# One-core mixer and experts kernel: convolution folding, down projection, table loads and PE's waits rearranged

### What does this kernel compute?

```python
x = L0_attn_hidden_states                       # (2, 1024, 128)
x = x + _layernorm(attn(_layernorm(x)))
x = x + _layernorm(ffn(_layernorm(x)))

# attn: projections with a causal 4-tap convolution per channel, then a delta rule in chunks of 32
q = silu(_causal_dwconv(h @ w_q, conv_q_w)); k = ...; v = ...
beta = sigmoid(h @ w_b)
...                                             # triangular solve per chunk, scan over chunks
firs = [_causal_dwconv(v, f) for f in (fir1, fir3, fir7, fir15, fir31)]
streams = firs + [delta_out, v]
hmid = gelu([h, mean |streams|] @ gate_w1 + gate_b1)
wts = softplus(hmid @ gate_w2 + gate_b2) + 0.02 # normalised over the seven streams
o = rmsnorm(sum of streams * wts) * norm_w;  return o @ w_o

# ffn: 16 experts of 64 hidden units, 2 chosen for each token, and a shared expert of 128
cw = top-2 of softmax(h @ Wg.T)
z = einsum('te,teh,ehd->td', cw, u * silu(g), W2);  return z + shared(h)
```

### What was edited?

It does the following:

- The taps are folded into the projections' weights on DVE alone: the taps are loaded as rows broadcast over the partitions, and one elementwise product for each of v, k and q makes `wtap`. The weights have semaphores of their own; PE's transposes and matmuls ahead of the first tile are gone, but for the router's transpose, which comes after the first transposes of x.
- The experts' down projection has tokens as its output's rows: four matmuls of 128 x 128 x 128 in the place of one with 512 columns. The copy of the sum on ACT and four transposes a tile are gone.
- x's row statistics are made for tiles 1 to 3 together.
- ACT evaluates one element with a function ahead of the place where that function's table is next needed.
- `keep_warm` issues products of the identity into a bank of PSUM that nobody reads: 180 of them, 103 in the first two tiles and as tile 2 begins, 77 in the last tile.
- The sequences of PE, ACT and DVE are permuted.

```diff
-        diag = ffn[:, 0:3, :].rearrange("p i (t n) -> p i t n", t=4)
+        convrow = ffn[:, 0:3, :]
...
+        proj = [(convrow[:, i, :], w.rearrange("c k -> (c k)").partition_broadcast(128)) for i, w in ((2, conv_v), (1, conv_k), (0, conv_q))]
...
+            def tables_of(function):
+
+                c = spare[0]
+                spare[0] += 1
+                eng.activation(aspare[:, c:c + 1], one[:, :], function)
...
-            def z_features(k):
-                eng.wait_ge(s["z_ps"], (PAIRS + 1) * (k + 1))
-                eng.activation(zT[:, :], bank(7), ACT.Copy).then_inc(s["zT_ready"], 1)
...
+            eng.wait_ge(w_proj, W_PROJ)
+            for i in (2, 1, 0):
+                V.tensor_tensor(wtap[:, i, :, :], wraw[:, i, :].unsqueeze(1).to_broadcast([128, 4, 128]),
+                                convrow[:, i, :].rearrange("p (c t) -> p t c", t=4), ALU.mult).then_inc(wtap_ready, 1)
...
-            for i in range(3):
-                for t in range(4):
-                    last = V.tensor_scalar(diag[:, i, t, :], ident, convw[:, i, t:t + 1], None, ALU.mult)
...
-            next_norm(1, 0)
-            next_norm(1, 1)
-            next_norm(2, 0)
-            next_norm(2, 1)
-            next_norm(3, 0)
             values_back(0)
+            rest_norm(0)
+            rest_norm(1)
+            betas_back(0)
+            inverse_norms(0)
             late_weights()
-            betas_back(0)
             centre_down()
-            inverse_norms(0)
             normalise(0)
...
-            for i in range(3):
-                T.transpose(bank(0)[:, 128 * i:128 * i + 128], wraw[:, i, :], ident)
-            T.transpose(bank(0)[:, 384:400], wg_raw[:, :], cst[0:E, 0:E]).then_inc(wprep_pe, 1)
-            eng.wait_ge(wprep, 2)
-            for i in range(3):
-                mm(bank(1 + i), wrawT[:, i, :], diag[:, i, :, :].rearrange("p t n -> p (t n)")).then_inc(wprep_pe, 1)
-            eng.wait_ge(wprep, 5)
...
-                mm(bank(7), w2[:, j - 1, :] if j else ws2[:, :], hT[:, ((PAIRS + 1) * k + j) % 2, :],
-                   start=j == 0, stop=j == PAIRS).then_inc(s["z_ps"], 1)
-
-            def expert_tokens(k):
-                eng.wait_ge(s["zT_ready"], k + 1)
-                transposes(4, lambda a: zT[:, 128 * a:128 * a + 128]).then_inc(s["yo_ps"], 1)
+                for a in range(A):
+                    t = mm(bank(7)[:, 128 * a:128 * a + 128], hT[:, ((PAIRS + 1) * k + j) % 2, 128 * a:128 * a + 128],
+                           w2[:, j - 1, :] if j else ws2[:, :], start=j == 0 and a == 0, stop=j == PAIRS and a == A - 1)
+                t.then_inc(s["z_ps"], 1)
+
+            def keep_warm(n, times):
+
+                for _ in range(times):
+                    mm(bank(n)[:, 0:128], ident, ident)
...
             norm_rows(0)
-            fir(0, 0, 0, 2)
-            fir(0, 0, 2, 4)
+            keep_warm(5, 32)
             grams(0, 0)
             grams(0, 1)
+            fir(0, 0, 0, 2)
+            level(0, 0)
...
             logits(3)
+            expert_weights(2, 6)
+            keep_warm(1, 3)
             expert_gate(2, 7)
             expert_up(2, 7)
-            expert_down(2, 5)
-            logits(3)
+            expert_down(2, 6)
+            keep_warm(1, 2)
             expert_weights(2, 7)
-            expert_down(2, 6)
+            keep_warm(1, 27)
             expert_gate(2, 8)
+            keep_warm(1, 3)
+            expert_weights(2, 8)
+            keep_warm(1, 3)
+            mixed_transposes(3)
             expert_up(2, 8)
+            output_projection(3)
             expert_down(2, 7)
-            expert_weights(2, 8)
             expert_down(2, 8)
-            expert_tokens(2)
-            mixed_transposes(3)
-            output_projection(3)
+            keep_warm(1, 28)
             x2_transposes(3)
+            keep_warm(1, 3)
             router(3)
```

More of the change, by code:

```diff
@@ L306, in build @@
             h_ready      an expert's hidden layer
-            z_ps         an expert's part of the sum
-            zT_ready     the sum in SBUF
-            yo_ps        ... token-major, in PSUM
+            z_ps         an expert's part of the sum, token-major
             y_ready      the tile's result
@@ L365, in _ @@
             with nc.allow_non_contiguous_dma("weights, once"):
+                for dst, src in proj:
+                    eng.dma_start(dst, src).then_inc(w_proj, 16)
+                eng.dma_start(cst[:, :], consts[:, 0:C_HEAD]).then_inc(w_cst, 16)
                 for dst, src in early:
@@ L613, in _ @@
             y_squares(0)
+            tokens_to_features(2)
+            x_norm(3)
             x1_norm(0)
+            tables_of(ACT.Silu)
+            values(2)
             x2_features(0)
+            values_by_phase(2)
+            silu_and_square(2, 0)
+            tables_of(ACT.Exp)
             router_exp(0)
-            tokens_to_features(2)
+            tables_of(ACT.Silu)
             expert(0, 0)
-            x_norm(3)
+            betas(2)
+            expert(0, 1)
+            silu_and_square(2, 1)
             scan_u(1, 0)
-            values(2)
-            values_by_phase(2)
+            expert(0, 2)
             scan_u(1, 1)
-            silu_and_square(2, 0)
             scan_u(1, 2)
-            betas(2)
-            silu_and_square(2, 1)
+            expert(0, 3)
             scan_u(1, 3)
-            expert(0, 1)
             scan_u(1, 4)
             norms_back(2)
-            expert(0, 2)
             scan_u(1, 5)
+            expert(0, 4)
             scan_u(1, 6)
-            expert(0, 3)
+            expert(0, 5)
             scan_u(1, 7)
-            expert(0, 4)
             scan_out(1)
@@ L640, in _ @@
             gate_statistics(1)
+            tables_of(ACT.Gelu)
             gate(1, 0)
             gate(1, 1)
+            tables_of(ACT.Silu)
+            expert(0, 6)
+            tables_of(ACT.Ln)
             softplus(1)
-            expert(0, 5)
+            tables_of(ACT.Silu)
+            expert(0, 7)
             fir_out(2, 0)
+            mix_square(1)
             fir_out(2, 1)
-            mix_square(1)
-            expert(0, 6)
             fir_out(2, 2)
+            fir_out(2, 3)
@@ L666, in _ @@
+            tables_of(ACT.Exp)
+            router_exp(1)
+            yo_squares(0)
+            tables_of(ACT.Silu)
+            expert(1, 0)
+            scan_u(2, 0)
+            betas(3)
+            expert(1, 1)
+            silu_and_square(3, 1)
+            scan_u(2, 1)
+            expert(1, 2)
             scan_u(2, 2)
-            silu_and_square(3, 0)
             scan_u(2, 3)
-            betas(3)
+            expert(1, 3)
             scan_u(2, 4)
-            silu_and_square(3, 1)
+            expert(1, 4)
@@ L687, in _ @@
+            expert(1, 7)
             fir_out(3, 0)
[L688 removed]
+            fir_out(3, 1)
             mix_square(2)
[L690 to L691 removed]
             fir_out(3, 2)
+            fir_out(3, 3)
+            v_stream(3)
             o_features(2)
[L694 removed]
             y_squares(2)
[L696 removed]
             expert(1, 8)
[L698 removed]
             x1_norm(2)
             x2_features(2)
+            tables_of(ACT.Exp)
@@ L708, in _ @@
             scan_u(3, 1)
+            scan_u(3, 2)
             expert(2, 3)
-            scan_u(3, 2)
             scan_u(3, 3)
+            scan_u(3, 4)
             expert(2, 4)
-            scan_u(3, 4)
             scan_u(3, 5)
             scan_u(3, 6)
-            expert(2, 5)
             scan_u(3, 7)
@@ L719, in _ @@
             delta_stream(3)
-            expert(2, 6)
+            expert(2, 5)
             gate_statistics(3)
+            tables_of(ACT.Gelu)
             gate(3, 0)
             gate(3, 1)
+            tables_of(ACT.Silu)
+            expert(2, 6)
+            tables_of(ACT.Ln)
+            softplus(3)
+            tables_of(ACT.Silu)
             expert(2, 7)
-            softplus(3)
+            mix_square(3)
             expert(2, 8)
-            mix_square(3)
-            z_features(2)
-            yo_squares(2)
             o_features(3)
             y_squares(3)
+            yo_squares(2)
             x1_norm(3)
             x2_features(3)
+            tables_of(ACT.Exp)
             router_exp(3)
+            tables_of(ACT.Silu)
             expert(3, 0)
@@ L1117, in _ @@
             level(1, 2)
+            level(1, 3)
+            level(1, 4)
             logits_out(0)
+            level(1, 5)
             mix_weights(0)
@@ L1122, in _ @@
             mix_streams(0, 2)
-            level(1, 3)
+            level(1, 6)
             mix_norm(0)
-            level(1, 4)
-            level(1, 5)
+            level(1, 7)
+            level(1, 8)
+            level(1, 9)
             statistics(1, 0)
-            statistics(1, 1)
-            level(1, 6)
             residual(0, 0)
             residual(0, 1)
-            level(1, 7)
-            level(1, 8)
+            statistics(1, 1)
             statistics(1, 2)
```

(207 more changed lines are left out.)

547 lines of the change are left out of this document (244 added, 303 removed).

### Where does the old version spend its time?

How to read it: one execution, slowest core, us unless ns; L and a number is a source line. 1 busy time by engine, 2 the same in 40 slices (tenths; PEclk the granted TensorE clock), 3 DMA queues, 4 the chain that set the end, 5 groups by cost and what they waited for, 6 DMA issues and landing times.

```text
span 478.9 us, 15017 instructions
## 1 busy us (share of the span) xinstructions
PE 387.8 (81%) x6702; PEld 235.9 (49%) x6702; DVE 293.7 (61%) x923; ACT 162.0 (34%) x314; POOL 6.9 (1%) x13
## 2 busy tenths in 40 slices
PE   0897878978945699997997999989869999334992
PEld 0346864565934445644763455557445444023330
DVE  5673785136498914746888724678888432874543
ACT  2250103304621543065233432743331229233211
POOL 1000000000010000000010000000100000000000
PEclk9895898967886599898998999999997999755997
DMA  8870000600000033000000150000000000000000
GB/s 262 184 145 14 3 6 3 133 3 3 4 0 3 0 78 59 4 3 2 1 1 1 48 112 3 3 1 2 1 1 26 3 3 2 0 22 0 1 0 23
DMA packets 22104, 13.95 MB, mean 29 GB/s; under 512 B 7132, under 2 KB 20552, under 8 KB 21912
## 3 DMA queue, kind: packets, MB, share of 16 engines
q1 hardware_dynamic: 20968, 11.74, 10.9%
q10 hardware_dynamic: 1072, 1.25, 0.9%
HBM read 10.84 MB, written 2.15 MB: 27 GB/s over the span
## 4 chain that ended last, share of the span: by engine, by line
PE 62%; DVE 25%; ACT 7%; issue 4%; DMA 1%; ACTq 0%; DVEq 0%
PE PS L1350 47%; PE PS L1365 12%; PE PS L1371 3%; DVE SM L965 2%; DVE rs L770 2%; DVE rs L768 2%; DVE rs L769 2%; DVE x_all L797 1%; ACT x2n L451 1%; ACT L539 1%; DVE S L920 1%; ACT ysq L445 1%; DVE st L775 1%; DVE XV L906 1%; DMA x_all<-L_attn_hidden_states 1%
## 5 line engine op out<-in xcount | busy, mean ns | idle before, releaser
L1350 PE MATMUL PS<-x2T,w 128*128 128x512 f32 x128 | 70.5, 644 | 1.9 <-DVE ffn L1036 1.9
L1350 PE MATMUL PS<-xnT,wtap 128*128 128x512 f32 x96 | 49.7, 649 | 1.4 <-ACT xnT L427 1.4
L1365 PE MATMUL PS<-XV,sq 32*32 32x64 f32 (+1 forms) x2560 | 42.3, 221 | 10.5 <-DVE sq L909 8.9
L1365 PEld LDWEIGHTS PS<-XV,sq 32*32 32x32 f32 x2560 | 37.1, 115 | 21.7 <-DVE sq L909 12.4
L1350 PEld LDWEIGHTS PS<-toep,v 128*128 128x128 f32 (+1 forms) x288 | 38.7, 204 | 6.9 <-issue 4.8
L1350 PE MATMUL PS<-toep,v 128*128 128x128 f32 (+2 forms) x288 | 41.4, 293 | 0.0
L1350 PE MATMUL PS<-ffn,w 128*128 128x512 f32 x64 | 36.2, 665 | 6.3 <-DVE ffn L1050 6.3
L564 ACT ACTIVATE ffn<-PS 128x512 f32<-128x512 f32 x36 | 21.5, 597 | 44.5 <-PE PS L1350 41.6
L1050 DVE TENSOR_TENSOR ffn<-ffn,PS 128x512 f32<-128x512 f32 x36 | 24.6, 682 | 14.1 <-PE PS L1350 13.9
L500 ACT ACTIVATE u<-PS 128x64 f32<-128x64 f32 x32 | 7.2, 224 | 72.6 <-PE PS L1365 72.6
L920 DVE TENSOR_TENSOR S<-S,PS 128x64 f32<-128x64 f32 x32 | 6.9, 216 | 38.7 <-PE PS L1365 38.4
(11 more groups left out here) (184 smaller groups left out, 633.1 us busy)
## 6 DMA issues: line engine op xcount, KB each, us to landing
v<-v_phases SPq DMA_DIRECT2D x16, 288.0 KB, 4.8
x_all<-L_attn_hidden_states ACTq DMA_DIRECT2D x8, 128.0 KB, 5.6
toep<-fir_matrix SPq DMA_DIRECT2D x1, 1024.0 KB, 7.4
w<-L_ffn_W SPq DMA_DIRECT2D x4, 256.0 KB
v_phases<-vP SPq DMA_DIRECT2D x4, 256.0 KB, 2.7
out<-x_all SPq DMA_DIRECT2D x8, 128.0 KB, 2.0
toep<-fir_matrix SPq DMA_DIRECT2D x1, 512.0 KB, 7.4
w<-L_ffn_W SPq DMA_DIRECT2D x1, 512.0 KB
```

The costliest lines, as they stand in the source:

```text
L1350: return T.matmul(o, lhsT, rhs, start=start, stop=stop)
L1365: t = T.matmul(o[q, :], lhsT[q, :], rhs[q, :], start=start, stop=stop, tile_position=(32 * h, 32 * h))
```

### How long did it take before?

| | |
|---|---|
| time, median of 3 runs | 482.03 us (481.43 to 482.74) |
| the profiled execution | 480.45 us, span 478.9 us |
| PE busy | 387.8 us, 81% |
| PE weight loads busy | 235.9 us, 49% |
| DVE busy | 293.7 us, 61% |
| ScalarE (ACT) busy | 162.0 us, 34% |
| chain that ended last | PE 62%, DVE 25%, ACT 7%, issue 4% |
| mean granted clock of PE | 0.877 |

### Did it help?

Change in run time: -5.1%.

The changed kernel takes 456.79 us (median, 455.59 to 459.89), the kernel before beside it 481.73 us. The ratio is 0.949, with a 95% interval of 0.944 to 0.954: 25 us less. The profiled execution took 457.69 us, its span is 456.1 us.

The account below looks back on a forecast made before the run. Bounds: a serial DVE and PE chain ahead of the first projection, a nearly always busy PE in the middle, a DVE chain then PE alone in the last tile. Gains of 7+3, 5 and 7 us, 22 off 482: about 460 us (447 to 474).

Parts of the forecast that it names:

- The start: Ahead of the first projection and up to 48 us: 7 us from the folding, 3 us more from filled waits.
- the middle: PE nearly always busy, often at the low clock: 5 us for all such stretches, the better order of work included.
- the end: Last tile: PE kept busy, no copy or transposes of the sum, tables ahead, undivided mixing; counted as 7 us.
- the cold work: Middle, 150 to 180 us: about 10 us of PE's work at the low level would take 5 us at the high.
- the better order of work: Middle: the permuted sequence, given no size of its own but included in the 5 us for all low-clock stretches.
- the expected 7 us: Start: the chain of diagonal matrices and PE's folding goes, three elementwise products replace it while x is normalised; 7 us.
- filled waits give 3 us: Start, 36 to 48 us at clock 0.55: filled waits and inverse norms ahead of the late weights give 3 us more.
- the copy and the transposes of the sum: Last tile: dropping the copy of the sum (0.61 us) and its transposes saves about 1.3 us.
- Keeping PE busy there: Last tile, clock 0.50 from 430 to 440 us: transposes, output projection and first expert steps save about 3.5 us.
- The table loads moved ahead and the undivided mixing: Last tile: table loads placed ahead and an undivided mixing save about 2.5 us together.
- The down projection: Experts' steps at the end: eight short instructions, 0.84 us, against two of 0.44 us; even to within 1 us over nine steps.
- The way to the other side: Unread products ahead of ready work in PE's queue cost up to 70 us; half exposed, about 495 us; slower: 0.06.

### Why was the prediction right in its sum and wrong in its parts?

The kernel became 25 us faster, from 481.7 to 456.8 us; 460 us were predicted. The sum held by luck. The start was forecast 13 us too good (10 us gained; it became 3.1 us longer), the middle 16 us too low (5 against 20.7 us), and the end about 2 us too good (7 against 5.2 us); these errors cancelled.

**The main cause is the new order of the work.** With the order of before, but the folding on DVE and the new down projection kept, the kernel took 485.4 us. With the new order and none of the products that nobody reads it took 458.2 us. That is 27 us for the order (and the table loads in it, which bring nothing).

One part of the order was put back by itself. In the new order the next tile's projections stand where PE used to wait for the second layer norm. With them, and the steps of ACT and DVE that follow them, back inside the scan, the new order without products took 489.5 instead of 458.2 us. Between the ends of the first and the second scan that wait was 8.2 us before, 0.4 us in the new order, and 9.2 us with the projections put back. PE then stayed at a granted clock of 0.50 from 140 to 165 us, while in the new order it was at 1.00 from 145 to 155 us. So work that has to be done pays twice in this wait: the time of the wait is used, and PE does its work at 2.4 GHz around it. The Trainium skill, "TensorE: Matmul & The Clock Gate", Part 1, says that activity releases the throttle and that an idle PE falls back; the rows here agree for this stretch.

This is not shown to be all of the 27 us. It fits the second stretch, from the end of tile 0's scan to that of tile 1's, which is 8.5 us shorter than before without any product. From the end of tile 2's scan to that of tile 3's the wait for the layer norm even grew, from 1.5 to 6.5 us, and the stretch still is 6.3 us shorter; there 20 of 50 matmul instructions for the experts' gates and up projections have moved into other stretches. How much each other move (levels, FIRs, experts) brings was not run.

**The middle was forecast at 5 us, and this is the step that failed.** From the end of tile 0's scan to the end of tile 3's the changed kernel takes 264.0 us and the kernel before 284.7 us: 20.7 us. Without any of the products it still is 18.4 us. I had read the low clock from 150 to 180 us and halved the price of the cold work, and had put the better order of work at next to nothing beside it. But PE is idle for 8.4 of these 30 us, and 8.2 us are one wait, for the second layer norm; I had not asked what PE waited for there, nor what the permuted sequence put into that wait.

**The start was forecast at 10 us, and nothing was left of it.** The first projection began at 14.1 us instead of 19.8, and the first grams 5.1 us earlier, so the folding did leave the path; the expected 7 us was 5.7. From 36 to 48 us PE ran at a clock of 1.00 instead of 0.55, as forecast, and it was the products that nobody reads that did it: without them it was 0.53. But the first scan ended at 110.9 us instead of 107.8. About 2 us of that are the grams of tile 1, which now come before it and which the middle is spared. And the low level came later, at 65 to 75 us and a clock near 0.5, after PE had been busy for only 2.65 us of the five before. In four profiles of the new order without the products of the first tiles the first scan ended at 102.9 to 106.0 us. So the forecast step that failed here is that filled waits give 3 us: with the products in them the head start of the folding was gone.

**The end was forecast at 7 us and gave 5.2 us.** The mixing without experts' steps between gave 1.3 us, from the logits to the transposes of the mixed streams (18.9 to 17.6 us); the copy and the transposes of the sum gave about 1.3 us, as the rows had said. Keeping PE busy there was put at 3.5 us; the 77 products of the last tile together measured 4.0 us (454.2 against 458.2 us), a part of it ahead of the last stretch. The table loads moved ahead and the undivided mixing were put at 2.5 us together; the loads gave 0: the kernel without them took 454.7 us. There are 31 table loads in both kernels, the logarithm's is placed ahead and then undone by the exponential's, and 3.9 us pass from logits to logarithm in both kernels. The Trainium skill, "ScalarE: Activation LUTs", section "Table sets: the hidden batching unit", says that one set holds both exp and ln and that ln and exp together need one load; this trace shows two loads of 1.28 us each tile, so the two functions did not share one here. The Trainium skill, "ScalarE: Activation LUTs", section "What ACT_TABLE_LOAD costs", gives about 1283 ns for the load itself, and the trace agrees (1283 ns).

**The down projection was held to be even.** In the new order without products, the old form took 463.0 us against 458.2 us. So the new form is worth up to 4.8 us, of which the last tile shows 2.1 us; the rest may be where the copy and transposes were put. In the order of before it was worth nothing that shows.

**The way to the other side did not come about.** It was that the products stand in PE's queue ahead of ready work and cost up to 70 us. The 180 products take 48.8 us of PE's busy time, but on balance they cost and bring nothing: 456.8 us with them and 458.2 us without, at the same ratio of 0.949 to the kernel before. The 77 late ones stand in long waits for DVE and ACT and bring 4.0 us; the 103 ahead of them, mostly in the first two tiles, likely lose 2 to 3 us again.

### What carries over to other kernels?

When PE sits at the low clock, look first at the wait ahead of it and for real work that can be moved into that wait; here taking such work out again cost 31 us, while products that nobody reads had a net worth of next to nothing. Measure filler by the place: keep it where a long wait stands right before work on the critical path (the last tile, 4 us), and leave it out where another engine sets the pace anyway. Cut both traces at the same milestones before giving a gain to a cause: a head start of 5.7 us at the first projection was lost within the same tile.

### What did the runs show of the hardware that was not expected?

The products kept the clock up to 65 us, but not afterwards. In the changed kernel PE was busy for 2.65 us from 60 to 65 us at a clock of 1.00, and then for all of 65 to 75 us at about 0.5. Both the kernel with all its tables loaded ahead and the one without show this fall, the second with 0.50 and 0.51 in the same two stretches.

The column of the granted clock does not fit the durations in the first microseconds of these profiles. It shows 1.00 from the start, though PE had hardly worked (0.37 us busy in the first 12 us of the changed kernel). Four transposes of 128 x 128 fp32 values each, of x at the start of the changed kernel, then of the second layer norm in the kernel before (granted clock 0.50) and in the new order without products (1.00):

```profile
L1387 PE MATMUL PS<-cst,xn x4: 418/418/444, 11.6 to 12.3; 128*128 128x128 f32 x4
L1371 PE MATMUL PS<-cst,x2n x4: 421/421/477, 159.5 to 160.2; 128*128 128x128 f32 x4
L1387 PE MATMUL PS<-cst,x2n x4: 273/273/333, 152.2 to 152.6; 128*128 128x128 f32 x4
```

So PE began at the pace of the low level, whatever the column shows. The Trainium skill, "TensorE: Matmul & The Clock Gate", Part 1, calls the throttled state the default; these durations agree with it.
